# Eight layers that hand over their sum half by half, an RMS norm from a known variance, and another order of the first heads' prologue

**Profile.** One profiled execution on the slowest core, in us unless ns is written; L12 is line 12 of the kernel. 1 busy time (PEld: TensorE's weight loads), 2 busy tenths in 40 slices (PEclk: granted clock), 3 DMA queues, 4 the chain that ended last, 5 costly groups with the idle time before them and its releaser, 6 DMA issues.

```text
span 1405.0 us, 15957 instructions
## 1 busy us (share of the span) xinstructions
PE 1248.2 (89%) x5437; PEld 903.7 (64%) x5437; DVE 1015.3 (72%) x1204; ACT 760.2 (54%) x1654; POOL 537.8 (38%) x316
## 2 busy tenths in 40 slices
PE   8898579999999999888966899999999889999867
PEld 4455256676767666356743778777776578888635
DVE  3769598989898996317955999999996543333447
ACT  3452466767677776363335656665664344333257
POOL 1205463544445450107713544334340255655300
PEclk9999678999999999989987999999999899999979
DMA  2000211121212110105203222122210233434100
GB/s 100 4 5 0 97 68 45 54 71 53 72 53 71 53 42 1 44 6 135 79 1 112 83 83 85 56 86 90 90 38 1 91 107 112 122 106 108 42 0 31
DMA packets 36006, 87.72 MB, mean 62 GB/s; under 512 B 6384, under 2 KB 12160, under 8 KB 35555
## 3 DMA queue, kind: packets, MB, share of 16 engines
q1 hardware_dynamic: 35939, 86.86, 19.7%
HBM read 85.33 MB, written 1.50 MB: 62 GB/s over the span
## 4 chain that ended last, share of the span: by engine, by line
PE 74%; DVE 11%; ACT 7%; issue 5%; DMA 1%; POOL 1%; SPq 0%; DVEq 0%; ACTq 0%; POOLq 0%
PE bank L1655 12%; PE bank L1672 7%; PE bank L848 6%; PE bank L1194 5%; PE bank L788 4%; PE bank L1261 4%; PE bank L858 4%; PE bank L828 4%; PE bank L133 3%; PE bank L1207 3%; PE bank L838 2%; PE bank L820 2%; PE bank L460 2%; PE bank L1249 2%; PE bank L1221 2%
## 5 line engine op out<-in xcount | busy, mean ns | idle before, releaser
L584 POOL TENSOR_TENSOR arena<-arena 128x1024 f32<-128x1024 f32 x64 | 185.4, 2898 | 253.3 <-DVE arena L591 241.0
L591 DVE TENSOR_TENSOR_SCAN arena<-arena 128x1024 f32<-128x1024 f32 x64 | 158.7, 2480 | 2.7 <-ACT arena L574 2.7
L598 DVE TENSOR_TENSOR arena<-arena 128x1024 f32<-128x1024 f32 x64 | 119.2, 1862 | 0.1
L1853 POOL TENSOR_TENSOR arena<-arena 128x512 f32<-128x512 f32 x68 | 95.0, 1402 | 63.0 <-DVE arena L1800 51.7
L1785 DVE TENSOR_TENSOR hidden_low<-arena,hidden_high 128x512 fp32r<-128x512 f32 x68 | 55.6, 853 | 77.2 <-ACT hidden_high L1722 76.8
L902 ACT ACTIVATE arena<-bank,arena 128x256 f32<-128x256 f32 x128 | 70.2, 569 | 73.3 <-DVE arena L985 73.3
L1655 PE MATMUL bank<-h_high,w_high 128*128 128x512 f32 x272 | 108.5, 399 | 1.4 <-ACT arena L512 0.8
L1655 PE MATMUL bank<-h_low,w_high 128*128 128x512 f32 x272 | 107.6, 396 | 0.0
L1655 PE MATMUL bank<-h_high,w_low 128*128 128x512 f32 x272 | 107.3, 394 | 0.0
L1800 DVE TENSOR_TENSOR arena<-arena,bank 128x512 f32<-128x512 f32 x68 | 46.1, 685 | 74.7 <-PE bank L1655 55.2
L1821 POOL TENSOR_TENSOR w_low<-arena,w_high 128x512 fp32r<-128x512 f32 x34 | 51.2, 1505 | 124.0 <-ACT w_high L1702 123.5
(11 more groups left out here) (285 smaller groups left out, 3423.2 us busy)
## 6 DMA issues: line engine op xcount, KB each, us to landing
arena<-s_bc_dram SPq DMA_DIRECT2D x32, 1024.0 KB, 5.4
arena<-in_l2e_w_dram SPq DMA_DIRECT2D x25, 256.0 KB, 3.6
arena<-in_l_w_dram SPq DMA_DIRECT2D x16, 384.0 KB, 3.1
arena<-l2e_share_dram SPq DMA_DIRECT2D x20, 256.0 KB, 4.0
arena<-l1e_share_dram SPq DMA_DIRECT2D x18, 256.0 KB, 4.0
arena<-in_l_qk_dram SPq DMA_DIRECT2D x16, 256.0 KB, 5.8
arena<-in_l2e_w_dram SPq DMA_DIRECT2D x25, 128.0 KB, 3.3
arena<-in_l1e_w_dram SPq DMA_DIRECT2D x9, 256.0 KB, 3.8
```

Of the source, the lines that this page charges most:

```text
L584: pool.tensor_tensor(self.fed[e][:, :], self.du[:, e, :], self.bc[n % 2][:, 0, :], ALU.mult).then_inc(self.fed_ready, 1)
L591: dve.tensor_tensor_scan(self.state[e][:, :], self.decay[e][:, :, :].rearrange("p b l -> p (b l)"), self.fed[e][:, :], 0.0, ALU.mult, ALU. ...
L598: eng.tensor_tensor(self.state[e][:, :], self.state[e][:, :], self.bc[n % 2][:, 1, :], ALU.mult).then_inc(self.weighed_ready, 1)
L1853: pool.tensor_tensor(self.hidden[:, t, :], self.gated[:, t, :], self.row_share[s][:, half(t)], ALU.mult).then_inc(self.hidden_ready, 1)
```

**Old kernel.**

- time, median of 3 runs: 1414.4 us
- the profiled execution: its time and its span: 1406.83 us, 1405.0 us
- PE busy, share of the span: 1248.2 us, 89%
- DVE busy: 1015.3 us, 72%
- ACT busy: 760.2 us, 54%
- POOL busy: 537.8 us, 38%
- the chain that ended last: PE, DVE, ACT, issue: 74%, 11%, 7%, 5%
- mean granted TensorE clock: 0.928

**Reference program.**

```python
x = x + L0_xattn(layernorm(x), ctx)     # attention of the context, 4 batches of 256
x = x + L0_ffn(layernorm(x))            # gated FFN, weights rounded to NF4
x = x + L1_xattn(layernorm(x), ctx)     # 16 heads, RMS-normed queries and keys
x = x + L1_ffn(layernorm(x))            # 16 experts of 64, 4 chosen, and a shared one
x = x + L2_xattn(ctx, layernorm(x))     # selective scan over the context, gated by silu(layernorm(x))
x = x + L2_ffn(layernorm(x))            # block: y = layernorm(x);
                                        #   y += causal_attention(rmsnorm(y) * w1)
                                        #   y += experts(rmsnorm(y) * w2)    16 experts of 176, 6 chosen
x = x + L3_xattn(ctx, layernorm(x))     # second selective scan, gated as above
x = x + L3_ffn(layernorm(x))            # ternary weights, quantised relu squared

layernorm(x) = (x - mean(x)) / sqrt(var(x) + 1e-5)
rmsnorm(y)   = y * rsqrt(mean(y * y) + 1e-6)
```

**Modification.**

`x_added` counts halves: each layer raises it once when the first 512 tokens of x are done and once for the rest, and the next layer's mean waits half by half (`ready(eng, t)`; without a t it still waits for both). In the expert layer `down_done` is raised for each half in the last chunk. The RMS norm of the causal layer becomes `NormOfNormed`: with v the variance of x, the mean square of y is v / (v + eps), so VectorE multiplies the variance by exp(-ln(v + eps)) that ScalarE has computed. In the context heads the product of the two gains moves behind the norm, GpSimd waits for the heads' inputs before its first feeds, and the normed keys and row maxima of head 0 come before the second part of the first scan step, with the steps of ScalarE and GpSimd reordered to match. The NF4 layer spreads the log series over its first 2*(CH-1) turns instead of all 2*CH.

```diff
@@ Norm
     def tensor_mean(self, pe):
         c = self.c
-        self.ready(pe)
         if self.weight is None:
             for t in range(NH):
+                self.ready(pe, t)
                 for k in range(DC):
...
@@ Norm.scalar
-            act.activation(c.bank[2 + t][:, :], c.squares[:, 0, half(t)], ACT.Exp, scale=-0.5).then_inc(self.rstd_ready, 1)
+            if self.second is None:
+                act.activation(c.bank[2 + t][:, :], c.squares[:, 0, half(t)], ACT.Exp,
+                               scale=-0.5).then_inc(self.rstd_ready, 1)
+            else:
+                act.activation(c.squares[:, 1, half(t)], c.squares[:, 0, half(t)], ACT.Exp,
+                               scale=-0.5).then_inc(self.rstd_ready, 1)
+                act.activation(c.squares[:, 0, half(t)], c.squares[:, 0, half(t)], ACT.Exp,
+                               scale=-1.0).then_inc(self.second.inverse_ready, 1)
@@ Norm.vector_end
                 dve.tensor_tensor(self.dst[:, :, half(t)], c.centred[:, :, half(t)], twice(rstd[:, :]),
                                   ALU.mult).then_inc(self.done, 1)
+                if self.second is not None:
+                    self.second.vector_mean(dve, t)
@@ new
+class NormOfNormed:
...
+    def vector_mean(self, dve, t):
+        c = self.c
+        dve.wait_ge(self.inverse_ready, t + 1)
+        dve.tensor_tensor(c.bank[2 + t][:, :], c.bank[2 + t][:, :], c.squares[:, 0, half(t)],
+                          ALU.mult).then_inc(self.mean_ready, 1)
+
+    def scalar(self, act):
+        c = self.c
+        for t in range(NH):
+            act.wait_ge(self.mean_ready, t + 1 + self.past["mean_ready"])
+            act.activation(c.squares[:, 0, half(t)], c.bank[2 + t][:, :], ACT.Ln, bias=self.eps).then_inc(self.ln_ready, 1)
+            act.wait_ge(self.ln_ready, t + 1 + self.past["ln_ready"])
+            act.activation(c.bank[2 + t][:, :], c.squares[:, 0, half(t)], ACT.Exp, scale=-0.5).then_inc(self.rstd_ready, 1)
...
@@ ScanLayer.vector
-            dve.tensor_tensor(c.x[:, :, at], c.x[:, :, at], self.gate[:, :, at], ALU.add).then_inc(self.added, 1)
-        dve.wait_ge(self.added, BATCH + self.past["added"])
-        dve.sem_inc(self.x_added, 1)
+            ins = dve.tensor_tensor(c.x[:, :, at], c.x[:, :, at], self.gate[:, :, at], ALU.add)
+            if b % 2:
+                ins.then_inc(self.x_added, 1)
@@ KeyNormedHeads.scalar
             if j:
                 exps(j - 1)
+            if j == 1:
+                self.guest.decay_step(act, 1, 1)
...
-                for e in range(2):
+                for e in range(1 if j == 0 else 2):
                     self.guest.decay_step(act, j + 1, e)
@@ KeyNormedHeads.vector
                 guest.weigh_step(dve, j, 0)
                 guest.sum_step(dve, j, 0)
+                if j == 0:
+                    normalise(0)
+                    for b in range(BATCH):
+                        row_max(0, b)
                 guest.scan_step(dve, j, 1)
...
-            if j < self.HEADS:
+            if 0 < j < self.HEADS:
                 for b in range(BATCH):
                     row_max(j, b)
@@ KeyNormedHeads.gpsimd
         split(0)
+        self.ready(pool)
         for e in range(2):
             guest.feed_step(pool, 0, e)
         for j in range(self.HEADS):
-            if j + 1 < guest.STATES:
+            if 0 < j < guest.STATES - 1:
                 guest.feed_step(pool, j + 1, 0)
             for t in range(NH):
...
+            if j == 0:
+                guest.feed_step(pool, 1, 0)
             if j + 1 < guest.STATES:
                 guest.feed_step(pool, j + 1, 1)
@@ ContextHeads.vector
+        self.norm.vector(dve, between=self.scan.vector_begin)
+        self.parts.vector(dve)
         dve.wait_ge(self.loaded, 32)
         dve.tensor_tensor(self.gain[:, :], self.gains[:, 0:1], self.gains[:, 1:2], ALU.mult).then_inc(self.gain_ready, 1)
-        self.norm.vector(dve, between=self.scan.vector_begin)
-        self.parts.vector(dve)
@@ Experts.tensor, down, and Experts.vector
-            mm.then_inc(self.down_done, 1)
+                if last or t == NH - 1:
+                    mm.then_inc(self.down_done, 1)
...
-        dve.wait_ge(self.down_done, self.chunks + self.past["down_done"])
         for t in range(NH):
+            dve.wait_ge(self.down_done, self.chunks + t + self.past["down_done"])
             for f in range(DC):
                 to = c.x[:, f, half(t)]
-                dve.tensor_tensor(to, to, c.bank[4 + 2 * t + f][:, :], ALU.add).then_inc(self.added, 1)
-        dve.wait_ge(self.added, 4 + self.past["added"])
-        dve.sem_inc(self.x_added, 1)
+                ins = dve.tensor_tensor(to, to, c.bank[4 + 2 * t + f][:, :], ALU.add)
+            ins.then_inc(self.x_added, 1)
@@ CausalLayer.scalar
-        self.norm.scalar(act)
-        self.heads.scalar_first(act)
+        self.norm.scalar(act, self.heads.scalar_first)
         self.rms1.scalar(act)
@@ NF4FFN.vector
-                self.scan.vector_series(dve, range(series * (n - 1) // (2 * self.CH), series * n // (2 * self.CH)))
+                turns = 2 * (self.CH - 1)
+                if n <= turns:
+                    self.scan.vector_series(dve, range(series * (n - 1) // turns, series * n // turns))
@@ ready_for
-            def ready(eng):
+            def ready(eng, t=NH - 1):
...
-                    eng.wait_ge(x_added, n)
+                    eng.wait_ge(x_added, NH * (n - 1) + t + 1)
```

More of the change, by code:

```diff
@@ L106, in __init__ @@
         self.c, self.src, self.dst, self.eps, self.ready, self.weight = core, src, dst, eps, ready, weight
-        self.table = table
+        self.table, self.second = table, None
         centre = 0 if weight is not None else NH
@@ L140, in scalar @@
             act.preload_act_table_set("natural_log_exp_and_others")
-        self.ready(act)
         for t in range(NH):
@@ L144, in scalar @@
                 act.wait_ge(self.centred_ready, t + 1 + self.past["centred_ready"])
+            else:
+                self.ready(act, t)
             act.activation(c.squares[:, :, half(t)], (c.centred if self.weight is None else self.src)[:, :, half(t)],
@@ L163, in vector_centre @@
         c = self.c
-        self.ready(dve)
         if self.weight is None:
@@ L173, in vector_end @@
         for t in range(NH):
-            rstd = c.bank[2 + t]
+            rstd = c.bank[2 + t] if self.second is None else c.squares[:, 1, half(t)]
             dve.wait_ge(self.rstd_ready, t + 1 + self.past["rstd_ready"])
@@ L184, in vector_end, with wait, __init__, vector @@
                 last.then_inc(self.done, 1)
-    def wait(self, eng):
-        eng.wait_ge(self.done, NH + self.past["done"])
+    def wait(self, eng, t=NH - 1):
+        eng.wait_ge(self.done, t + 1 + self.past["done"])
+class NormOfNormed:
+    def __init__(self, core, src, dst, eps, weight, loaded):
+        self.c, self.src, self.dst, self.eps, self.weight, self.loaded = core, src, dst, eps, weight, loaded
+        self.inverse_ready = core.sem("norm_inverse_ready")
+        (self.mean_ready, self.ln_ready, self.rstd_ready, self.done), self.past = core.signals(
+            "norm", mean_ready=NH, ln_ready=NH, rstd_ready=NH, done=NH)
+    def vector_mean(self, dve, t):
[10 more added lines that the diff above has]
+            act.activation(c.bank[2 + t][:, :], c.squares[:, 0, half(t)], ACT.Exp, scale=-0.5).then_inc(self.rstd_ready, 1)
+    def vector(self, dve):
+        c = self.c
+        dve.wait_ge(self.loaded, 16)
+        for t in range(NH):
+            dve.wait_ge(self.rstd_ready, t + 1 + self.past["rstd_ready"])
+            for k in range(DC):
+                last = dve.scalar_tensor_tensor(
+                    out=self.dst[:, k, half(t)], in0=self.src[:, k, half(t)], scalar=self.weight[:, k:k + 1],
+                    in1=c.bank[2 + t][:, :], op0=ALU.mult, op1=ALU.mult)
+            last.then_inc(self.done, 1)
 class ContextAttention:
@@ L212, in __init__ @@
             "heads", w0_loaded=32, proj_ready=4, q_copied=2, k_copied=2, scores_ready=4, max_ready=4, exp_ready=8,
-            rsum_ready=4, probs_ready=8, turned=4, turned_copied=4, mixed=4, added=4)
+            rsum_ready=4, probs_ready=8, turned=4, turned_copied=4, mixed=4, added=2)
     def sync_load(self, sp):
@@ L253, in mix @@
             if b:
-                pe.wait_ge(self.updated, b)
+                pe.wait_ge(self.updated if b % 2 else self.x_added, (b + 1) // 2)
             for m in range(2):
@@ L346, in add @@
             dve.tensor_tensor(xs, xs, c.bank[7][:, :].rearrange("p (m l) -> p m l", m=2),
-                              ALU.add).then_inc(self.updated, 1)
+                              ALU.add).then_inc(self.updated if b % 2 == 0 else self.x_added, 1)
         row_max(0)
@@ L364, in vector @@
         add(3)
-        dve.wait_ge(self.updated, BATCH)
-        dve.sem_inc(self.x_added, 1)
     def gpsimd(self, pool):
@@ L617, in __init__ @@
         self.scan = scan
```

(52 more changed lines are left out.)

**Estimate beforehand.** It took the chain of waits between layers, through short vector and scalar steps with TensorE idle, as the bound. Savings 5.0 + 5.2 + 1 + 5 + 7 = 23 us from 1414.4 gave 1391 us, range 1382 to 1401.

**Effect.** Run time went down by 1.7%.

The changed kernel takes 1389.69 us (median of 4 runs, 1385.64 to 1391.27) against 1412.86 us before (4 runs); the ratio is 0.9832, 95% interval 0.9804 to 0.986: faster, by about 23 us (1.7%).

The account below looks back on a forecast made before the run.

Parts of the forecast that it names:

- Hand-over: Between layers: adds to x leave the chain of waits; 5.0 us expert layers, 5.2 us scan layers, about 1 us first attention.
- The 1 us behind the first attention: Hand-over term: behind the first attention, about 1 us of adds leaves the chain.
- RMS norm: Causal layer: variance products, 5.38 us, and the square give way to one 0.7 us product and short scalar steps; about 5 us.
- Context heads: Heads' prologue: earlier centring, shorter h_low split and earlier normed keys; together about 7 us.
- The wait for the context load: Context heads: with the gain moved back, the mean instead of the load sets the start, some 3 us earlier.
- GpSimd's feeds held back for h_low: Context heads: h_low takes 4.43 us beside GpSimd, 2.36 in the causal layer; holding feeds back gives about 2 us.
- The new order: Context heads: normed keys before the second scan allow earlier first exponentials, but scan, feed and weights' split come later; 2 us.
- the strongest way to a slower kernel: Postponed second scan holds the second head's weight split and TensorE 10 us and more, packed series delays NF4; 1420 us.
- Log series: NF4 layer: packing the series into fewer turns is worth nothing either way, since VectorE has little room there.

**Why the change gained what it did.**

The main cause is the hand-over by halves: the mean of the next norm now begins while the last adds to x still run, and in most places at full clock. With it alone taken back (the mean waits for the whole sum, and the expert layers add only after their last down product) the kernel takes 1406.07 us against 1389.69: 16.4 of the 23 us. The squares and products of the RMS norm put back cost 4.2 us, the gain product put back in front of the norm 2.9 us, and the first heads' old order 1.7 us. These three are small beside the spread of the runs, so they rest on the stages read from the traces. Together the four are 25.2 us where the whole change brought 23.2; the runs of one kernel spread over 5 us and more, so the parts agree with the whole within that. The forecast of 1391 us was right, but partly by luck: its largest term was 5.2 us too small, and the others together 3 to 4 us too large.

**Hand-over, forecast 11.2 us, measured 16.4.** The mechanism was right; the terms were mis-sized. They counted the time of the adds only: 2.49 us behind an expert layer, 2.6 us behind a scan layer, and about 1 us behind the first attention. TensorE's own time in the mean was put at nothing. But behind the first expert layer and the first scan layer TensorE had stood idle for 2.63 and 3.52 us, and the mean that followed was granted a clock of 0.69 and 0.62, 5.34 and 5.90 us for eight products. In the changed kernel TensorE goes from the last down products of the first expert layer straight into the mean of the first half; there, behind the first scan layer and behind the second expert layer the eight products take 3.6 to 4.0 us at full clock. So the mean's first half fits under the last adds: from the last add to centring, VectorE's first step of the norm, it was 3.8 to 4.0 us behind both expert layers and both scan layers, and is now, in the order of the layers, 0.4, none, 0.9 and 1.2 us. With the old hand-over put back the wait was 3.8 to 3.9 us at each, and the clock at the first two fell to 0.69 and 0.61 again. Where the changed kernel still has a slow mean, behind the second scan layer (5.65 us, clock 0.65), the gain is smaller: 2.7 us against 3.9 at the first scan layer. The 1 us behind the first attention did not come: from the last add to centring it is 4.02 us before and 4.03 after, and VectorE is busy with other work until it centres.

Clock and overlap can be told apart behind the first expert layer. A kernel which put only the wait for the whole sum back kept the early adds; there, after an idle time of 1.38 us instead of 2.57, its mean was still fast, and centring began 2.08 us after the last add, between the 0.42 of the changed kernel and the 3.77 of the old hand-over. So the two are worth about 1.7 us each at this border. That kernel took 1399.35 us, 9.7 us more than the changed one; the other 6.7 us came with the loss of the early adds. The rows of the first expert layer's border account for 2.9 of them (1.2 us of adds, 1.7 us of the mean); where the rest lies is not shown.

**RMS norm, forecast 5 us, measured 4.2 (3.9 in the stage).** From the end of y to the end of h_low, the low part that VectorE splits off the norm's result, it is 5.1 us shorter than with the squares and products put back (7.71 against 12.86 us), as forecast. But from the start of centring y itself takes 1.3 us longer (10.38 against 9.12 us), which the forecast left out. About half of this is ScalarE's: the second exponential and two weight splits now stand ahead of the root of the second half, which is done 0.6 us later. The other half is y's first half on VectorE, 1.86 us long where it was 1.22. It now reads its root from `squares`, where it was read from a bank, and it runs beside GpSimd's split of the weights; the second half of y, with GpSimd idle, took 1.21. VectorE and GpSimd of the changed kernel:

```profile
740.20 1.86 DVE L184 TENSOR_TENSOR y<-centred,squares 128x1024 f32<-128x1024 f32 x1 [2.05 <-ACT squares L158]
```

```profile
739.71 1.27 POOL L1461 TENSOR_TENSOR w_low<-arena,w_high 128x512 fp32r<-128x512 f32 x1
```

And h_low, 2.4 us before, takes 4.40 us: it now comes while GpSimd still feeds the scan. Its first half was begun at 747.11 and took 3.27 us instead of 1.22; GpSimd's feed ended at 749.29, and 2.2 us after that both halves were done. The Trainium skill, page "SBUF — State Buffer", section "Who interferes with whom", says that a VectorE instruction with two inputs in SBUF contends with a GpSimd instruction that reads SBUF, and calls the port pair that they share an exclusive lock. The trace agrees with a block and not with a sharing of bandwidth: at half speed beside the feed the first half would have ended at about 749.4 us, an estimate, and it ended at 750.4. A faster norm ran into feeds that the slower one had missed.

**Context heads, forecast 7 us, measured 4.7 in the prologue, 1.0 of it given back at the layer's end.** The prologue is counted from the NF4 layer's last add to the fourth head's group of transposes: 129.56 us before, 124.83 in the changed kernel. Three terms:

- The wait for the context load, forecast 3 us: right. With the gain product back in front, the heads' prologue is 3.7 us longer and the kernel 2.9 us.
- GpSimd's feeds held back for h_low, forecast 2 us: h_low did fall from 4.43 to 2.43 us, but the wait adds nothing to the term above. With the feeds free it took 2.43 us too, because the norm is now done before the scan's rows land at 164.3 us; with the gain product in front again, and so a late norm, it took 2.43 us with the feeds held. Either is enough. The step failed in counting one saving as two.
- The new order, forecast 2 us: 1.7 us. Counted from the NF4 layer's last add the first exponentials come at 32.2 us instead of 39.9 with the old order, but TensorE then waits 8.57 us for the second head's low weights, which GpSimd splits behind the postponed feed. This is the very wait that the forecast named as the strongest way to a slower kernel. It came, and it cost little: with the split moved ahead, the keys begin 9.3 us earlier and the kernel takes 1390.65 us, no less. So this wait does not set the pace. VectorE is busy for 93% of the time from 184 to 275 us, and GpSimd's squares wait behind the feeds; that the scan's steps set the pace is read from these rows, and no run changed them.

What the forecast did not see: in the last pair of heads the second add of each half no longer counts in `added`, on which TensorE waits for a free bank, but in `x_added`; so TensorE waits for one add more than before. TensorE of the changed kernel:

```profile
571.31 1.98 PE L901 MATMUL bank<-arena 128*128 128x512 f32 x4 [0.78 <-DVE x L1041]
```

The last add comes 2.76 us after the one before it, where it was 1.71 before (573.34 to 575.05). All seven profiled kernels with this count show it. No run took it away, so 1.0 us as its price is read from the rows.

**Log series, forecast nothing.** No run undid it alone. The NF4 layer, from the first attention's last add to its own last adds, took 97.8 us before and 98.0 to 99.5 us in profiles of the changed kernel and its variants, among kernels that are the same in that layer. A gain is not seen.

**To carry to other kernels.**

Where one layer ends in short vector steps and the next begins with a matrix product, hand over in parts: the gain is not only the vector time that is hidden but the clock that TensorE keeps when it need not wait (here eight products in 3.6 to 4.0 us instead of 5.3 to 6.0), so price the product behind a wait at both levels. When a stage is made earlier, look at what it will then run beside: here a faster norm met GpSimd's feeds, and a freed TensorE met a split that stood behind them. And two steps that each take away the same wait are to be counted once. A count that is moved from one semaphore to another must still carry every wait that used it.

**What the runs showed of the hardware.**

- Behind the first expert layer an idle time of TensorE of 1.38 us left the next mean at 2.4 GHz throughout, one of 2.57 us did not (granted clock 0.69, between 1.2 and 2.4 GHz). But 0.81 us behind the second scan layer came with 0.65. So the idle time just before a product doesn't alone tell its clock.
- Single stretches at the lower clock also come in the midst of steady work: in the changed kernel's profile one context head, 321 to 347 us, took 25.6 us at a granted clock of 0.87, where its neighbours took 24.0; in the kernel whose means wait for the whole sum the same head took 24.0 us at 0.93. At 1.7 us each, such stretches are as large as the smaller parts of this change, and they are one reason why those were read from stages and not from total times.
- VectorE and GpSimd can each be held up by the other. Half of h_low, begun while GpSimd's feeds ran, took 3.27 us instead of 1.22; where h_low had begun first, it kept its 2.43 us and the pair of feeds took 5.23 us instead of 4.70.
